# An adaLN block in fp32 on one core: the last keys and values folded ahead of the last queries, late statistics tile by tile, GpSimd's low rows between weights

## The chip, the core and the metric

One NeuronCore of a Trainium2 chip runs the whole program. The metric is the device time of one execution in microseconds (us); lower is better. TensorE (PE in the profile) multiplies matrices, VectorE (DVE), ScalarE (ACT) and GpSimd (POOL) work elementwise, SyncE (SP) issues most of the DMA transfers. Every engine runs its own list of instructions in order; they wait for one another by semaphores that the kernel sets by hand.

## What is computed

Four sequences of 1024 tokens with 512 features go through linear attention and a gated feed-forward layer with 4-bit weights, each with a scale, shift and gate from a condition vector:

```python
h = _layernorm(x) * (1 + ca) + sa
Q = elu(h @ wq.T + bq) + 1;  K = elu(h @ wk.T + bk) + 1;  V = h @ wv.T + bv     # 16 heads of 32
KV = einsum('bhsd,bhse->bhde', K, V);  K_sum = sum(K, axis=-2)
out = einsum('bhsd,bhde->bhse', Q, KV) / (einsum('bhsd,bhd->bhs', Q, K_sum)[..., None] + 1e-08)
x = x + ga * (out @ wo.T + bo)
h = _layernorm(x) * (1 + cb) + sb
y = einsum('bsi,hi->bsh', silu(h @ w_gate.T) * (h @ w_up.T), w_down)     # inner 1408, weights nibble * group scale
x = x + gb * y / sqrt(mean(y * y) + 1e-06)
```

## The kernel before

**Blocks.** The tokens are worked on in eight blocks of 512 (sequence e, half j), first all of attention, then all of the feed-forward part. Where precision asks for it, a matrix is kept as a high and a low part (hi, lo), and a product is then two or three matmuls (`split_matmul`, whose matmuls all carry line 114).

**Attention.** For a sequence b, TensorE projects keys and values tile by tile (128 tokens) and adds them up in `kv_heads`. When the last tile is in, VectorE makes of it the sums of the keys by head and the masked `kv_sb`: that is `finish_kv`, the fold. The queries come in four chunks k of 128 features; VectorE's `take_q` adds their two parts. The fold of sequence e is used while sequence e + 1 is projected: its transpose times wo, times the gate, is the matrix m; the queries, divided by their denominators, times m are the attention output, which `take_o` adds to x.

**The last sequence** has none behind it. Its outputs are made in `last_outputs`, one list for VectorE and one for TensorE: denominators for half 0, the transposed fold (`take_kv_t`), its product with wo, `last_make_m`, the spread reciprocals, `last_scale_q`, and `last_times_m`, with what is left of the block before (`times_m(b, e, 1, t)`) in between. Into the same lists goes the input of feed-forward block 0: TensorE turns four chunks c (`then["turn"](c)`), ScalarE scales and shifts them into two alternating buffers `h2_full` (`modulate_first`), and VectorE splits them into hi and lo (`split_first(c)`). ScalarE can fill a buffer again only when the chunk before last has been split, and two of TensorE's products with wo wait for chunks 2 and 3 to have left their banks.

**Late statistics.** The last three blocks of attention (`LAST_TILES`) get mean and squares from ScalarE: `last_mean(i, t)` and `last_square(i, t)`, with the semaphore `last_stat` counting both. The 1/sqrt chain on them (`last_chain`, steps 0 to 15 on tiny tiles) is spread over VectorE's instructions in feed-forward block 0; steps 13 to 15 write the results beside the three blocks, which SP then stores.

**The feed-forward part.** A block runs over 11 tiles f of 128 hidden features. One tile is one round: TensorE makes gate and up for four groups g of 128 input features (`gate_up`, 16 matmuls), and between them the down product (`down`, 12 matmuls) of the tile two rounds back (`LAG = 2`). ScalarE evicts group 0 (line 1672), VectorE scales and adds groups 1 to 3 (line 1799, six instructions a round). After group 1 VectorE multiplies silu(gate) by up of the tile before (`product`, line 1782), ScalarE copies it to `hid_hi` (line 1641) and GpSimd subtracts for `hid_lo` (line 1581); TensorE's `down` needs both. In rounds 4 to 7 the next block's input is turned (four transposes each), evicted twice by ScalarE and split by VectorE.

**Down weights in block 0.** They are unpacked once, tile by tile, in block 0: VectorE's `unpack(f)` (lines 1717 and 1720), GpSimd's `expand(f)`, which first makes `down_full` (line 1550), then waits for ScalarE's copy `down_w[:, f, 0]` (line 1599) and subtracts for the low part `down_w[:, f, 1]` (line 1553). In round f, `unpack(f + 2)` ends VectorE's round, and `expand(f + 2)` as a whole stands ahead of `hid_lo` of tile f on GpSimd.

**SP's queue.** `load_more` waits for the last attention product, issues the gate-up weights of tiles 4 to 10 and then `load_words(f)` (the packed down words and their scale) for tiles 2 to 5, each waiting for `down_full` of tile f - 2. Behind it stand the stores of the three late blocks, which wait for the chain, and then the words of the remaining tiles (`blocks`).

## Time and profile before

| | |
|---|---|
| three runs | 1119.53, 1117.47, 1116.90 us |
| their median | 1117.47 us |
| the profiled execution | 1117.46 us, span 1115.8 us |
| TensorE busy | 1047.6 us (94%) |
| VectorE busy | 838.4 us (75%) |
| ScalarE busy | 528.0 us (47%) |
| GpSimd busy | 229.2 us (21%) |
| mean granted clock of TensorE | 0.978 of full speed |

The span is what the profile covers; the execution's own time is 1.7 us longer. Attention takes the first 483 us, the feed-forward part the rest. "Busy" is an average over stages with different limits, so a stage must be read by itself: who stands, from when to when, and whose result ended it. In a timeline a value in square brackets is the time for which the engine had stood before the instruction, with what released it. Line numbers are those of the code above.

### The profile page before, as it was taken

The page shows a single profiled execution, that of the slowest core. Times are in us where ns is not written, and L with a number is a line of the kernel's source. Part 1 is how long each engine was busy: PE and PEld are TensorE (multiplying, and loading weights), DVE is VectorE, ACT ScalarE, POOL GpSimd, SP SyncE. Part 2 cuts the span into 40 slices and gives each one's busy share as a digit, 9 for nine tenths or more (in the row PEclk, how much of TensorE's full clock was granted, in tenths as well). Part 3 has the DMA queues.
Part 4 walks back from the last instruction along what each step waited for, and adds up shares of the span by engine and source line. Part 5 has one row for each costly group of instructions (what it writes and reads, how often), then busy time and mean ns, then how long its engine had stood idle before and what let it go on. Part 6 is the DMA issues. An engine that isn't in the chain of part 4 may idle for free. (4 is left out here: it accounts for less than half of the span.)

```text
span 1115.8 us, 16680 instructions
## 1 busy us (share of the span) xinstructions
PE 1047.6 (94%) x5668; PEld 805.2 (72%) x5668; DVE 838.4 (75%) x1544; ACT 528.0 (47%) x886; POOL 229.2 (21%) x193
## 2 busy tenths in 40 slices
PE   4988999999999998978999999999999999999994
PEld 2756768777787776536777787877877878878883
DVE  4555687887788858638977877868878878788785
ACT  4534543525252534345546455465364554653532
POOL 0000020400120012204431231321312313213131
PEclk9988999999999999988999999999999999999997
DMA  9505211412231214244301021030030210200203
GB/s 349 200 8 168 91 56 58 143 57 96 76 124 57 96 58 151 77 169 160 126 4 39 1 86 39 1 109 17 12 113 1 85 38 1 86 1 11 76 1 123
DMA packets 29897, 88.11 MB, mean 79 GB/s; under 512 B 5236, under 2 KB 6644, under 8 KB 24312
## 3 DMA queue, kind: packets, MB, share of 16 engines
q1 hardware_dynamic: 26840, 72.22, 19.2%
q10 hardware_dynamic: 1968, 7.56, 1.8%
q0 software_dynamic: 1008, 7.34, 1.6%
q8 instruction: 40, 0.66, 0.2%
q14 instruction: 41, 0.34, 0.1%
HBM read 64.48 MB, written 22.63 MB: 78 GB/s over the span
## 5 line engine op out<-in xcount | busy, mean ns | idle before, releaser
L1799 DVE SCALAR_TENSOR_TENSOR acc<-bank,scale,acc 128x512 f32<-128x512 f32 x528 | 369.9, 744 | 111.5 <-PE bank L114 98.7
L114 PE MATMUL bank<-h_hi,gu_w 128*128 128x512 f32 x704 | 285.8, 406 | 7.8 <-DVE acc L1799 5.0
L114 PE MATMUL bank<-h_lo,gu_w 128*128 128x512 f32 x704 | 278.7, 396 | 0.0
L114 PE MATMUL bank<-down_w,hid_hi 128*128 128x512 f32 x704 | 218.9, 392 | 7.2 <-POOL hid_lo L1581 7.2
L1581 POOL TENSOR_TENSOR hid_lo<-gate,hid_hi 128x512 fp32r<-128x512 f32 x88 | 114.1, 1296 | 388.7 <-ACT hid_hi L1641 388.7
L114 PEld LDWEIGHTS bank<-h_hi,gu_w 128*128 128x128 f32 x704 | 133.0, 189 | 49.8 <-ACT h_full L1617 9.9
L114 PEld LDWEIGHTS bank<-down_w,hid_hi 128*128 128x128 f32 x704 | 131.7, 188 | 40.7 <-issue 9.7
L114 PEld LDWEIGHTS bank<-h_lo,gu_w 128*128 128x128 f32 x704 | 133.4, 189 | 29.9 <-issue 0.2
L1641 ACT ACTIVATE hid_hi<-gate 128x512 fp32r<-128x512 f32 x88 | 55.7, 633 | 182.6 <-DVE gate L1782 180.0
L114 PE MATMUL bank<-down_w,hid_lo 128*128 128x512 f32 x352 | 139.4, 396 | 0.0
L1672 ACT ACTIVATE acc<-bank,scale 128x512 f32<-128x512 f32 x176 | 110.9, 682 | 9.2 <-PE bank L114 7.2
L571 ACT ACTIVATE k_sb<-k_in 128x512 f32<-128x512 f32 x32 | 20.3, 633 | 168.6 <-DVE k_in L747 168.5
L1636 ACT ACTIVATE gate<-acc 128x512 f32<-128x512 f32 x88 | 55.6, 631 | 93.7 <-DVE acc L1799 92.2
L525 POOL TENSOR_TENSOR x<-x,ga_bo 128x512 f32<-128x512 f32 x28 | 39.7, 1447 | 218.2 <-DVE x L708 208.1
L114 PEld LDWEIGHTS bank<-down_w,hid_lo 128*128 128x128 f32 x352 | 66.3, 188 | 14.0
L114 PE MATMUL bank<-wk_hi,h_hi 128*128 128x512 f32 x128 | 55.4, 432 | 6.3 <-DVE k_in L747 3.9
L1782 DVE TENSOR_TENSOR gate<-gate,acc 128x512 f32<-128x512 f32 x88 | 60.0, 682 | 0.0
L761 DVE TENSOR_TENSOR q_sb<-q_exp,q_sb 128x512 f32<-128x512 f32 x32 | 26.9, 842 | 34.9 <-ACT q_sb L592 34.9
L114 PE MATMUL bank<-wv_hi,h_hi 128*128 128x512 f32 x128 | 50.6, 396 | 2.0 <-DVE wv_lo L902 2.0
L114 PE MATMUL bank<-wk_lo,h_hi 128*128 128x512 f32 x128 | 51.6, 403 | 0.0
L114 PE MATMUL bank<-h_hi,wq_hi 128*128 128x512 f32 x128 | 51.4, 402 | 0.0
L114 PE MATMUL bank<-wk_hi,h_lo 128*128 128x512 f32 x128 | 51.4, 402 | 0.0
(186 smaller groups left out, 1631.7 us busy)
## 6 DMA issues: line engine op xcount, KB each, us to landing
x_in<-x_after_attention SPq DMA_DIRECT2D x8, 1028.0 KB, 4.8
x_res<-x_after_attention SPq DMA_DIRECT2D x8, 1028.0 KB, 6.4
x_in<-in_x SPq DMA_DIRECT2D x8, 1024.0 KB, 5.0
x<-in_x SPq DMA_DIRECT2D x7, 1024.0 KB, 6.6
out<-o_sb POOLq DMA_DIRECT2D x7, 1024.0 KB, 9.1
words<-in_gu_down_words SPq DMA_DIRECT2D x22, 256.0 KB, 2.6
gate_up_values<-words SPq DMA_DIRECT2D x22, 256.0 KB, 2.0
gu_w<-gate_up_values SPq DMA_DIRECT2D x11, 512.0 KB, 8.0
```

The source lines that it names most:

```text
L114: last = nc.tensor.matmul(out, stationary, moving, start=start_first and i == 0, stop=stop_last and i == len(parts) - 1)
L525: last = nc.gpsimd.tensor_tensor(tile[:, t, 0:D], tile[:, t, 0:D], ga_bo[:], ALU.add)
L571: nc.scalar.activation(k_sb[t % 3][:], k_in[:], ACT.Relu, scale=-1.0).then_inc(k_relu_ready, 1)
L761: nc.vector.tensor_tensor(q_sb[j][:, k, :], q_exp[k % 2][:], q_sb[j][:, k, :], ALU.add).then_inc(q_ready, 1)
L1581: nc.gpsimd.tensor_tensor(hid_lo[s][:], gate[s][:], hid_hi[s][:].bitcast(F32), ALU.subtract).then_inc(hid_ready, 1)
L1636: nc.scalar.activation(gate[s][:], acc[s][0][:], ACT.Silu).then_inc(silu_ready, 1)
L1641: nc.scalar.activation(hid_hi[s][:], gate[s][:], ACT.Copy).then_inc(hid_hi_ready, 1)
L1672: nc.scalar.activation(acc[s][u][:], part[u][:], ACT.Identity, scale=scale[:, u, f, 0:1]).then_inc(acc_first, 1)
L1782: nc.vector.tensor_tensor(gate[s][:], gate[s][:], acc[s][1][:], ALU.mult).then_inc(prod_ready, 1)
L1799: nc.vector.scalar_tensor_tensor(acc[s][u][:], part[(2 * g + u) % 4][:], scale[:, u, f, g:g + 1], acc[s][u][:], ALU.mult, ALU.add).then_in ...
```

## The change

It has four parts, all in the order of work; no instruction is added or taken away.

1. VectorE folds the last keys and values ahead of the last query chunk instead of behind it, and the first two `split_first`, which stood ahead of that chunk, go behind it: chunk 0 ahead of `take_kv_t`, chunk 1 behind it, chunks 2 and 3 together behind the first two `last_make_m`.
2. ScalarE takes mean and squares of one token tile after another instead of four means and then four squares. The chain starts in round 2 instead of round 1.
3. SP issues the words of tile 6 ahead of the three late stores too.
4. GpSimd's `expand` is cut in two: `expand_full(f + 2)`, then `hid_lo` of tile f, then `expand_low(f + 2)`.

```diff
@@ last_mean, last_square
-        n = 2 * TT * i + t
+        n = 2 * (TT * i + t)
...
-        n = 2 * TT * i + TT + t
-        act.wait_ge(last_stat, n - 1)
+        n = 2 * (TT * i + t) + 1
+        act.wait_ge(last_stat, n)
@@ attention, scalar
-                for t in range(TT):
-                    last_mean(act, 0, t)
-                for t in range(TT):
-                    last_square(act, 0, t)
-                then["start"]()
...
+                for i in range(len(LAST_TILES)):
+                    for t in range(TT - 1 if i == 2 else TT):
+                        last_mean(act, i, t)
+                        last_square(act, i, t)
+                    if i == 0:
+                        then["start"]()
@@ attention, vector
                 for k in range(KC):
-                    if k == KC - 1:
+                    if k == KC - 1 and next_in:
                         for c in range(2):
-                            split_h(*following(b, j), c) if next_in else then["split_first"](c)
+                            split_h(*following(b, j), c)
+                    elif k == KC - 1:
+                        finish_kv(b)
                     take_q(b, j, k)
...
         def last_outputs(e):
-            finish_kv(LAST)
-            then["split_first"](2)
+            then["split_first"](0)
             take_kv_t(LAST)
+            then["split_first"](1)
...
             last_take_o(e, 1, 1)
-            then["split_first"](3)
+            for c in range(2, KC):
+                then["split_first"](c)
@@ mlp, sync
-            for f in range(2, 6):
+            for f in range(2, 7):
                 load_words(f)
@@ mlp, gpsimd
-        def expand(f):
+        def expand_full(f):
...
+        def expand_low(f):
+
             pool.wait_ge(down_hi_ready, f + 1)
...
                 if first and f + 2 < FC:
-                    expand(f + 2)
+                    expand_full(f + 2)
...
                                         ALU.subtract).then_inc(hid_ready, 1)
+                if first and f + 2 < FC:
+                    expand_low(f + 2)
@@ mlp, scalar
                     att["last_mean"](act, 2, TT - 1)
-                    for t in range(TT):
-                        att["last_square"](act, 2, t)
+                    att["last_square"](act, 2, TT - 1)
@@ mlp, vector
-                        step = 6 * (f - 1) + 2 * (g - 1) + u
+                        step = 6 * (f - 2) + 2 * (g - 1) + u
```

On VectorE, from the third query chunk of the last block to the transposed fold, before (L761 is `take_q`, L724 to L737 the fold, L1769 and L1771 a split):

```order
L761 TENSOR_TENSOR q_sb1<-q_exp0,q_sb1 128x512
L1769 CAST h2_hi0<-h2_full0 128x512
L1771 TENSOR_TENSOR h2_lo0<-h2_full0,h2_hi0 128x512
L1769 CAST h2_hi0<-h2_full1 128x512
L1771 TENSOR_TENSOR h2_lo0<-h2_full1,h2_hi0 128x512
L761 TENSOR_TENSOR q_sb1<-q_exp1,q_sb1 128x512
L724 COPY k_sum<-bank4 128x4
L726 TENSOR_SCALAR k_sum_heads<-const_sb,k_sum 128x32 x4
L731 SCALAR_TENSOR_TENSOR kv_sb<-bv_all,k_sum,bank4 128x128 x4
L737 TENSOR_TENSOR kv_sb<-kv_sb,const_sb 128x128 x4
L1769 CAST h2_hi0<-h2_full0 128x512
```

and now:

```order
L756 TENSOR_TENSOR q_sb1<-q_exp0,q_sb1 128x512
L719 COPY k_sum<-bank4 128x4
L721 TENSOR_SCALAR k_sum_heads<-const_sb,k_sum 128x32 x4
L726 SCALAR_TENSOR_TENSOR kv_sb<-bv_all,k_sum,bank4 128x128 x4
L732 TENSOR_TENSOR kv_sb<-kv_sb,const_sb 128x128 x4
L756 TENSOR_TENSOR q_sb1<-q_exp1,q_sb1 128x512
L1772 CAST h2_hi0<-h2_full0 128x512
L1774 TENSOR_TENSOR h2_lo0<-h2_full0,h2_hi0 128x512
L854 COPY kv_t<-bank7 128x512
L1772 CAST h2_hi0<-h2_full1 128x512
L1774 TENSOR_TENSOR h2_lo0<-h2_full1,h2_hi0 128x512
```

Both splits have moved behind the last query chunk, one of them behind the copy of the transposed fold too.

On VectorE in round 1 of feed-forward block 0, before (L1799 accumulates, L1782 is the product, L383 to L404 are the chain on 12 columns):

```order
L1799 SCALAR_TENSOR_TENSOR acc10<-bank0,scale,acc10 128x512
L383 TENSOR_SCALAR last_work0<-last_stats 128x12
L1799 SCALAR_TENSOR_TENSOR acc11<-bank5,scale,acc11 128x512
L387 TENSOR_SCALAR last_work2<-last_work0 128x12
L388 TENSOR_SCALAR last_work1<-last_work0 128x12
L1782 TENSOR_TENSOR gate0<-gate0,acc01 128x512
L1799 SCALAR_TENSOR_TENSOR acc10<-bank1,scale,acc10 128x512
L391 TENSOR_SCALAR last_pair<-last_work1 128x12
```

and now:

```order
L1802 SCALAR_TENSOR_TENSOR acc10<-bank0,scale,acc10 128x512
L1802 SCALAR_TENSOR_TENSOR acc11<-bank5,scale,acc11 128x512
L1785 TENSOR_TENSOR gate0<-gate0,acc01 128x512
L1802 SCALAR_TENSOR_TENSOR acc10<-bank1,scale,acc10 128x512
L1802 SCALAR_TENSOR_TENSOR acc11<-bank4,scale,acc11 128x512
```

The chain's first six steps have left this round; they stand in the same places of round 2.

On GpSimd in rounds 1 and 2 of that block, before (L1550 makes `down_full`, L1553 the low part, L1581 is `hid_lo`):

```order
L1550 TENSOR_TENSOR down_full<-raw1,down_scale1 128x512
L1553 TENSOR_TENSOR down_w<-down_full,down_w 128x512
L1581 TENSOR_TENSOR hid_lo1<-gate1,hid_hi1 128x512
L1550 TENSOR_TENSOR down_full<-raw0,down_scale0 128x512
L1553 TENSOR_TENSOR down_w<-down_full,down_w 128x512
L1581 TENSOR_TENSOR hid_lo0<-gate0,hid_hi0 128x512
```

and now:

```order
L1548 TENSOR_TENSOR down_full<-raw1,down_scale1 128x512
L1583 TENSOR_TENSOR hid_lo1<-gate1,hid_hi1 128x512
L1554 TENSOR_TENSOR down_w<-down_full,down_w 128x512
L1548 TENSOR_TENSOR down_full<-raw0,down_scale0 128x512
L1583 TENSOR_TENSOR hid_lo0<-gate0,hid_hi0 128x512
L1554 TENSOR_TENSOR down_w<-down_full,down_w 128x512
```

`hid_lo` has moved ahead of the low part of the weight two tiles on.

## Rows read from the trace of the kernel before

**Rows 1.** Timeline of TensorE, 415 to 441: start us, us, engine, line, operation [idle before].

```profile
435.78 0.39 PE L114 MATMUL bank<-m_hi,qn_lo 128*128 128x512 f32 x1
439.45 1.08 PE L1190 MATMUL bank<-q_sb,k_sum_heads 128*32 128x128 f32 x32 [3.29 <-issue]
```

**Rows 2.** Timeline of VectorE, 432 to 453, same columns.

```profile
433.93 0.41 DVE L1769 CAST h_hi<-h_full 128x512 fp32r<-128x512 f32 x1
...
436.05 0.68 DVE L761 TENSOR_TENSOR q_sb<-q_exp,q_sb 128x512 f32<-128x512 f32 x1
...
439.27 0.42 DVE L1769 CAST h_hi<-h_full 128x512 fp32r<-128x512 f32 x1
...
450.88 0.69 DVE L794 TENSOR_TENSOR m_last<-bank,ga_all 128x512 f32<-128x512 f32 x1 [2.46 <-PE bank L1208]
```

**Rows 3.** Timeline of SP's queue, 400 to 575: when it issued transfers.

```profile
483.79 3.38 SPq L1489 DMA_DIRECT2D gu_w<-gate_up_values  x7
...
517.75 1.68 SPq L354 DMA_DIRECT2D x_after_attention<-x  x2
...
522.64 1.21 SPq L1475 DMA_DIRECT2D down_scale<-in_down_scales  x1
```

**Rows 4.** Timeline of VectorE, 485 to 531.

```profile
497.93 0.49 DVE L1717 TENSOR_SCALAR raw<-raw,shift_sb 128x512 int32<-128x512 int32 x1 [8.64 <-DMA down_scale<-in_down_scales]
...
500.86 0.68 DVE L1782 TENSOR_TENSOR gate<-gate,acc 128x512 f32<-128x512 f32 x1
...
502.86 1.27 DVE L400 TENSOR_TENSOR last_work<-last_pair 128x12 f32<-128x12 f32 x1
...
507.98 0.75 DVE L1799 SCALAR_TENSOR_TENSOR acc<-bank,scale,acc 128x512 f32<-128x512 f32 x1 [1.03 <-PE bank L114]
508.65 0.16 DVE L400 TENSOR_TENSOR last_work<-last_pair 128x12 f32<-128x12 f32 x1
...
529.69 0.56 DVE L1717 TENSOR_SCALAR raw<-raw,shift_sb 128x512 int32<-128x512 int32 x1 [0.70 <-DMA down_scale<-in_down_scales]
```

**Rows 5.** Timeline of TensorE, 499 to 506.

```profile
499.59 0.80 PE L114 MATMUL bank<-h_hi,gu_w 128*128 128x512 f32 x1 [4.76 <-DVE acc L1799]
...
503.34 0.63 PE L114 MATMUL bank<-h_hi,gu_w 128*128 128x512 f32 x1
503.77 0.63 PE L114 MATMUL bank<-h_lo,gu_w 128*128 128x512 f32 x1
505.48 0.76 PE L114 MATMUL bank<-down_w,hid_hi 128*128 128x512 f32 x1 [1.08 <-POOL hid_lo L1581]
```

**Rows 6.** Waits of TensorE, 500 to 570: total us, times, longest us.

```profile
PE bank L114 <- POOL hid_lo L1581: 5.8, 8, 1.3
```

**Rows 7.** Timeline of GpSimd, 500 to 506.

```profile
502.81 1.30 POOL L1553 TENSOR_TENSOR down_w<-down_full,down_w 128x512 fp32r<-128x512 f32 x1 [2.69 <-ACT down_w L1599]
504.06 1.27 POOL L1581 TENSOR_TENSOR hid_lo<-gate,hid_hi 128x512 fp32r<-128x512 f32 x1
```

**Rows 8.** Timeline of ScalarE, 500 to 503.

```profile
501.58 0.63 ACT L1641 ACTIVATE hid_hi<-gate 128x512 fp32r<-128x512 f32 x1 [8.30 <-DVE gate L1782]
```

**Rows 9.** Windows, one a round: length, busy of PE, PEld, DVE, ACT, POOL, then clock.

```profile
509.58:517.64 8.06, 7.96 (x35) 6.21 (x34) 7.81 (x17) 3.65 (x6) 3.72 (x3) 0.99 0.12 39
517.64:525.47 7.83, 6.49 (x30) 4.83 (x29) 6.74 (x13) 5.09 (x8) 3.71 (x3) 1.00 0.93 370
525.47:533.31 7.84, 7.34 (x33) 5.49 (x33) 6.33 (x11) 4.50 (x7) 4.09 (x3) 1.00 0.44 136
548.99:556.39 7.40, 6.90 (x30) 5.31 (x30) 7.02 (x12) 3.05 (x5) 4.09 (x3) 1.00 0.90 293
556.39:563.77 7.38, 6.70 (x30) 5.19 (x29) 6.51 (x10) 3.06 (x5) 3.70 (x3) 1.00 0.21 83
571.15:577.62 6.47, 6.47 (x30) 5.27 (x29) 4.65 (x8) 2.53 (x4) 1.29 (x1) 1.00 0.00 1
620.22:627.31 7.09, 7.09 (x33) 5.57 (x32) 5.34 (x9) 3.98 (x6) 1.30 (x1) 1.00 0.02 3
```

## What I predict, before the changed kernel has run

> **What bounds the kernel now.** I first read the granted clock and busy time in stretches, then the timelines of the five engines where attention hands over to the feed-forward part (430 to 580 us). Outside that stretch TensorE is the bound: a round of the feed-forward loop (one tile f of 128 hidden features for 512 tokens) lasts 6.47 us with all 6.47 busy, and 7.09 with all 7.09 busy where four transposes and their evictions are added [rows 9]. A microsecond is to be had only where TensorE idles ahead of that, and the change touches four such places.
>
> (a) TensorE has finished at 436.17 and starts the denominators at 439.45, 3.29 us later [rows 1]. They need the folded keys and values and the last query tile, both made by VectorE, and VectorE is busy with these and other jobs until then: at 439.27 it starts what comes behind the fold [rows 2].
>
> (b) VectorE stands 8.64 us, until 497.93, for the down scale of tile 2, which lies on SP's queue behind seven loads of 512 KB issued at 483.79, when the last attention product is done [rows 3, 4]. TensorE waits for that too (4.76 us, to 499.59) [rows 5].
>
> (c) From 499.59 TensorE runs at 1.2 GHz (its spacing is 0.43 us a matmul, 503.34 to 503.77) and idles 1.08 us at 505.48 for hid_lo [rows 5]. GpSimd had made the low half of a weight first (502.81, 1.30 us) and only then, at 504.06, hid_lo [rows 7]; ScalarE's hid_hi had started at 501.58 [rows 8]. VectorE in turn stands 1.03 us for TensorE, until 507.98 [rows 4].
>
> (d) In later rounds the same order shows: TensorE waits 5.8 us in eight waits for hid_lo between 500 and 570 us [rows 6], and rounds take 7.84, 7.40 and 7.38 us with TensorE busy for 7.34, 6.90 and 6.70 of them [rows 9]. I cut rounds at the product of gate and up (line 1782), which gives the windows their bounds: p1 = 500.86, p2 = 509.58, p3 = 517.64, p4 = 525.47, p5 = 533.31, p7 = 548.99, p8 = 556.39, p9 = 563.77, p10 = 571.15.
>
> **The change part by part.** All sums are made against the profiled execution, 1117.46 us with a span of 1115.8; the median of the three runs is 1117.47, so nothing is added between them.
>
> *Folding ahead of the last query.* Two splits of the first feed-forward input, 433.93 to 436.05, or 2.12 us [rows 2], leave the place ahead of the last query and the fold. Query and fold keep their 3.22 us (436.05 to 439.27, rows 2), so the last query ends at about 437.25 and TensorE starts at 437.35. It had been free since 436.17, so 2.1 us are gained. Where do the splits go? One follows the query, while TensorE does denominators and turns the fold; the other stands behind kv_t, and the third and fourth behind the first two m_last. VectorE had 2.46 us idle ahead of 450.88, where it waits for the product with wo [rows 2]; the 2.1 us of moved splits stand ahead of that and fit into it with 0.3 to spare. If that cover is short, I lose what is missing, at most 1 us. From there to 483.79 TensorE is without a gap, so the 2.1 us reach the loads of (b), which are issued as much sooner; as their landing is what VectorE waits for, place (b) moves along and its length stays. **Term A: -2.1 us.**
>
> *Statistics tile by tile.* Same instructions; ScalarE has one square instead of four after its first two evictions of the new part. That brings ScalarE's eviction for tile 1 forward, but (b) ends later and swallows it: nothing. It costs something only if the mean's result made the square behind it wait; ScalarE idles between tiles there, so nothing again.
>
> *Chain from the third step.* Round 1 loses six small steps. Two of them stood ahead of p1: VectorE needs from 497.93 an unpack (0.9 us) and two accumulations (1.3 us), so p1 comes at 500.1 instead of 500.86. From then on only TensorE counts: from 499.59 it has 4 + 4 + 3 + 2 = 13 matmuls up to the first result for round 2, at 0.43 us 5.6 us, with 0.3 for two refills and 0.2 until the result can be read, so 505.8 instead of 507.98, provided hid_lo is there at 504.6. It is: hid_hi starts 0.72 us after the product (501.58 against 500.86) and lasts 0.63 [rows 4, 8], hid_lo 1.27 [rows 7], so about 502.8. **Term B: -2.1 us at p2**, between -1.5 (one of the small refills larger) and -2.9 (the clock rises sooner).
>
> The steps come back in rounds 2 to 4. What they cost there is seen in L400 on 12 columns: 1.27 us at 502.86, beside GpSimd's 1.30 from 502.81, and 0.16 at 508.65 with GpSimd idle [rows 4, 7]. GpSimd still has its two instructions behind each product, now starting some 0.5 us sooner, so other steps are hit, not fewer. Round p2 to p3 (8.06 us, TensorE busy for 7.96, rows 9) is TensorE catching up and stays: 8.1. Round p3 to p4 (7.83, busy 6.49) I sum for VectorE: product 0.6, four accumulations 2.7, unpack 0.9, two accumulations 1.3, six small steps 0.5, is 6.0; with two or three hits of 0.6 to 1.2 it is 7.2 to 8.4, and I take 7.9. **Term C: +0.2 us**, from -1.3 to +0.8.
>
> The Trainium skill, GPSIMD Engine Reference, section "Key points", says that GpSimd shares its SBUF interfaces with VectorE and contends with VectorE instructions that have two SBUF inputs or use a two-port mode. The 1.27 us agree; by that rule each of the seven or so steps with two inputs left for rounds 2 to 4 could be hit and C would be near +2.
>
> *GpSimd's low rows between weights.* hid_lo is ready 1.3 us (one instruction, rows 7) sooner after each product, and TensorE waits for it some 0.6 us a round (5.8 us less the two longest, 1.08 and 1.3, over six; rows 5, 6), so the wait is gone and what is late next is TensorE itself: 7.09 us with transposes, 6.47 without [rows 9]. p4 to p7 are three rounds with transposes, 23.5 us, now 3 x 7.1 = 21.3: -2.2. p7 to p8, 7.40: TensorE alone would allow 6.6, but VectorE is busy for 7.02 of it [rows 9], so 6.9: -0.5. p8 to p10, 2 x 7.38 to 2 x 6.47: -1.8. The low half is needed a round later, and is late by one instruction: nothing. VectorE is the next limit: 6.33 us busy in the round from 525.47, 7.02 in that from 548.99 and 6.51 in that from 556.39 [rows 9]; GpSimd's pair ends some 0.5 us sooner behind the product, so what the unpack loses beside it shrinks rather than grows, and 7.1 and 6.5 just hold. **Term D: -4.5 us**, from -2.8 to -5.2.
>
> *SP's queue.* The words of tile 6 go ahead of the stores of the last three blocks, those of tile 7 stay behind. Before, the first store was issued at 517.75 and tile 6's scale landed at 529.69, for which VectorE stood 0.70 us [rows 3, 4]: 12 us after p3. The stores now follow p4, the scale of tile 7 lands at p4 + 12, and VectorE wants it at p4 + 7.1 + 3.4 = p4 + 10.5. It stands 1.5 us there, of which a round of 7.1 with 6.3 to 7.0 of work absorbs some 0.3. **Term E: +1.2 us**, from 0 to +1.8.
>
> **Sum:** -2.1 - 2.1 + 0.2 - 4.5 + 1.2 = -7.3 us, so 1117.46 - 7.3 = **1110.2 us**. Nothing after p10 changes: TensorE has no gap from there.
>
> **The rivals.**
> - *Clean gain.* Tile 7's scale comes in time and the clock rises a little sooner, since TensorE is kept busier after 499.59: E = 0, C = -1.3, D = -4.8, with A and B (-4.2) -10.3 us, 1107.2. For it: TensorE's idle 1.08 us is what stood within the low stretch. Against: SP's order. 0.22.
> - *VectorE takes over as the pace.* Small steps and unpacks meet GpSimd in every round, rounds p4 to p7 take 7.5 (-1.0), p7 to p8 7.1 (-0.3), the last two 6.6 (-1.5): D = -2.8, C = +0.9, E = +1.0, with A and B -5.1 us, 1112.4. For it: its 7.02 us of 7.40. Against: part of that is time beside GpSimd, which shrinks. 0.20.
> - *It doesn't do what it says.* hid_lo early is worth nothing because TensorE then waits for a VectorE accumulation instead: only A and a little of B, -3 us, 1114.5. 0.05.
> - *Slower: the clock stays low.* The 4.76 us gap ahead of 499.59 grows, by up to 2 us, since ScalarE lets the short burst ahead of it go sooner; behind the gap TensorE is granted 1.2 GHz. A round there costs 28 x (0.43 - 0.23) = 5.6 us more (0.23 is 6.47 over 28 matmuls, rows 9). It decides from 1.3 further rounds at that clock; at two, +11.2 - 7.3 = +3.9 us, 1121.4. Against: the burst after 499.59 is denser than before. 0.03.
> The Trainium skill, TensorE: Matmul & The Clock Gate, section "HAM oscillation", says that waits for DMA between bursts throttle the clock again; the 1.2 GHz spacing behind the 4.76 us wait agrees.
>
> **How the numbers follow.** The forecast has 0.50. The range is 1106.9 to 1113.1: it takes in the clean gain and VectorE's pace, and leaves out the last two rivals and the far ends of the terms. A measurement can tell some 0.3% (3.35 us) from no change: faster by more 0.91, within 0.06, slower 0.03.
>
> **What would show it.** A: TensorE's gap ahead of the denominators is 1.2 us and the first feed-forward matmul comes at 481.1. B: no wait for hid_lo at the first down product; the rounds' products at p1 = 498.0 and p2 = 505.4. C: L400 still far over 158 ns, now in rounds 2 and 3. D: TensorE's waits for hid_lo all but gone, rounds p8 to p10 of 6.5 us. E: VectorE stands over 1 us for the scale of tile 7. Wrong would be, above all, rounds of 7.5 us and more with VectorE without idle time, or a stretch at half clock longer than before.

## The result, and the profile after

| | before | changed |
|---|---|---|
| runs | 1119.53, 1117.47, 1116.90, 1121.75 us | 1105.47, 1103.23, 1105.98, 1106.89 us |
| median | 1118.50 us | 1105.72 us |
| profiled execution, its span | 1117.46 us, 1115.8 us | 1105.47 us, 1103.8 us |

The ratio is 0.9882, with a 95% interval of 0.9857 to 0.9907. The change gains 12.0 us in the profiled pair and 12.8 by medians, where 7.3 were forecast. The direction was right, the time lies below the range.

The head of the changed kernel's page (busy us, then tenths in 40 slices of the span):

```profile
span 1103.8 us, 16681 instructions
PE 1041.9 (94%) x5668; PEld 803.1 (73%) x5668; DVE 835.5 (76%) x1544; ACT 528.7 (48%) x886; POOL 228.9 (21%) x193
PEclk9999999999999999999999999999999999999998
```

No instruction has gone (5668 matmuls in both). TensorE's busy time falls from 1047.6 to 1041.9 us, at a mean granted clock of 0.986 instead of 0.978; the rest of the 12 us was waiting. Timeline of TensorE in the changed kernel, 430 to 496 (start us, us, engine, line, operation [idle before]):

```profile
432.63 0.47 PE L114 MATMUL bank<-m_hi,qn_hi 128*128 128x512 f32 x1
...
436.16 1.08 PE L1188 MATMUL bank<-q_sb,k_sum_heads 128*32 128x128 f32 x32 [0.53 <-issue]
...
479.90 0.80 PE L114 MATMUL bank<-h_hi,gu_w 128*128 128x512 f32 x1
...
487.49 0.50 PE L114 MATMUL bank<-h_hi,gu_w 128*128 128x512 f32 x1 [0.70 <-ACT acc L1676]
...
495.79 0.79 PE L114 MATMUL bank<-h_hi,gu_w 128*128 128x512 f32 x1 [6.99 <-DVE acc L1802]
```

The gap ahead of the denominators is 0.53 us in place of 3.29 [rows 1]; the long wait behind the first feed-forward work is still there and has grown to 6.99 us (4.76 ahead of 499.59 in rows 5). Timeline of VectorE in the changed kernel, 430 to 531, same columns:

```profile
434.14 1.12 DVE L726 SCALAR_TENSOR_TENSOR kv_sb<-bv_all,k_sum,bank 128x128 f32<-128x128 f32 x4
435.17 0.89 DVE L732 TENSOR_TENSOR kv_sb<-kv_sb,const_sb 128x128 f32<-128x128 f32 x4
435.98 0.68 DVE L756 TENSOR_TENSOR q_sb<-q_exp,q_sb 128x512 f32<-128x512 f32 x1
...
447.59 0.69 DVE L789 TENSOR_TENSOR m_last<-bank,ga_all 128x512 f32<-128x512 f32 x1 [0.56 <-PE bank L1206]
...
494.12 0.49 DVE L1720 TENSOR_SCALAR raw<-raw,shift_sb 128x512 int32<-128x512 int32 x1 [8.13 <-DMA down_scale<-in_down_scales]
...
496.31 0.68 DVE L1785 TENSOR_TENSOR gate<-gate,acc 128x512 f32<-128x512 f32 x1
...
501.61 0.70 DVE L383 TENSOR_SCALAR last_work<-last_stats 128x12 f32<-128x12 f32 x1
...
502.88 0.16 DVE L387 TENSOR_SCALAR last_work<-last_work 128x12 f32<-128x12 f32 x1
...
505.02 0.74 DVE L400 TENSOR_TENSOR last_work<-last_pair 128x12 f32<-128x12 f32 x1
...
516.40 0.75 DVE L1802 SCALAR_TENSOR_TENSOR acc<-bank,scale,acc 128x512 f32<-128x512 f32 x1 [0.27 <-PE bank L114]
...
519.32 0.16 DVE L395 COPY x<-last_pair 128x8 f32<-128x8 f32 x1
...
520.05 0.75 DVE L395 COPY x_last<-last_pair 128x8 f32<-128x8 f32 x1
...
530.39 0.49 DVE L1720 TENSOR_SCALAR raw<-raw,shift_sb 128x512 int32<-128x512 int32 x1 [1.64 <-DMA down_scale<-in_down_scales]
```

Three things are to be seen. The denominators start at 436.16, when the fold has ended (435.17 + 0.89) and the last query (435.98 + 0.68) has not. The cover behind the moved splits held: 0.56 us idle is left at 447.59, of 2.46 [rows 2]. And from 494.12 to 516.40 VectorE shows no wait at all. Timeline of GpSimd in the changed kernel, 495 to 506 (same columns):

```profile
497.73 1.29 POOL L1583 TENSOR_TENSOR hid_lo<-gate,hid_hi 128x512 fp32r<-128x512 f32 x1 [1.42 <-ACT hid_hi L1645]
498.97 1.31 POOL L1554 TENSOR_TENSOR down_w<-down_full,down_w 128x512 fp32r<-128x512 f32 x1
501.11 1.17 POOL L1548 TENSOR_TENSOR down_full<-raw,down_scale 128x512 f32<-128x512 f16 x1 [0.82 <-DVE raw L1723]
504.45 1.29 POOL L1583 TENSOR_TENSOR hid_lo<-gate,hid_hi 128x512 fp32r<-128x512 f32 x1 [2.17 <-ACT hid_hi L1645]
```

`hid_lo` now starts 1.42 us after the product (497.73 against 496.31), where it took 3.20 (504.06 against 500.86, rows 4, 7). All waits of TensorE in the changed kernel between 500 and 570 us (total, times, longest), beside 5.8 us in eight for `hid_lo` before [rows 6]:

```profile
PE bank L1851 <- ACT acc L1676: 1.1, 2, 0.9
PE bank L114 <- DVE acc L1802: 0.4, 1, 0.4
```

Windows of the changed kernel from product to product (columns as in rows 9): rounds 1 to 5, 6, and the last two before p10.

```profile
496.31:503.03 6.72, 6.72 (x25) 4.91 (x24) 6.69 (x14) 3.64 (x6) 3.72 (x3) 0.80 0.23 59
503.03:510.54 7.51, 7.08 (x30) 5.23 (x29) 7.48 (x17) 3.65 (x6) 3.70 (x3) 1.00 0.20 52
510.54:518.06 7.52, 6.61 (x30) 4.47 (x29) 7.21 (x18) 5.10 (x8) 3.71 (x3) 1.00 0.17 52
518.06:525.24 7.18, 6.99 (x32) 5.26 (x31) 6.81 (x15) 4.39 (x7) 4.10 (x3) 1.00 0.89 366
525.24:533.28 8.04, 8.04 (x37) 6.32 (x37) 6.26 (x12) 4.50 (x7) 4.20 (x3) 1.00 0.61 166
533.28:539.84 6.56, 6.49 (x30) 4.80 (x29) 6.53 (x12) 4.39 (x7) 4.10 (x3) 1.00 0.18 60
546.40:552.84 6.44, 6.44 (x29) 5.24 (x29) 6.02 (x11) 3.05 (x5) 3.72 (x3) 1.00 0.53 213
552.84:559.29 6.45, 6.45 (x30) 5.25 (x29) 4.64 (x8) 3.05 (x5) 2.56 (x2) 1.00 0.00 0
```

In rounds 1 to 3 VectorE fills the window (6.69 of 6.72, 7.48 of 7.51, 7.21 of 7.52), at the end TensorE does (6.44 of 6.44). In round 1, at a granted clock of 0.80, TensorE is busy throughout as well (6.72 of 6.72); which of the two is the pace there, warm_after shows below.

For all kernels below I cut the trace at the same instructions: `up` (first matmul of the last output product of the block before, 432.63 here), `den` (denominators), `ff` (first feed-forward matmul), `un2` (unpack of tile 2), and the products p1 to p10. Lengths of the pieces in each profiled execution, in us:

| kernel | up-den | den-ff | ff-un2 | un2-p1 | p1-p2 | p2-p3 | p3-p4 | p4-p10 |
|---|---|---|---|---|---|---|---|---|
| before | 6.29 | 43.74 | 14.74 | 2.93 | 8.72 | 8.06 | 7.83 | 45.68 |
| changed | 3.53 | 43.74 | 14.22 | 2.19 | 6.72 | 7.51 | 7.52 | 41.23 |
| fold_only | 2.94 | 43.75 | 14.80 | 2.94 | 8.72 | 8.05 | 7.83 | 45.65 |
| pool_only | 6.14 | 43.74 | 14.83 | 2.93 | 7.50 | 7.53 | 7.18 | 40.84 |
| chain_stats | 6.08 | 45.18 | 14.51 | 2.18 | 7.59 | 8.05 | 8.05 | 45.67 |
| chain_no_w6 | 6.25 | 46.58 | 14.09 | 2.18 | 8.79 | 8.09 | 8.05 | 53.36 |
| no_pool | 3.61 | 43.75 | 15.02 | 2.18 | 8.78 | 8.06 | 8.06 | 45.69 |
| words7 | 3.55 | 43.74 | 14.08 | 2.19 | 6.74 | 7.54 | 7.53 | 40.90 |
| warm_before | 6.32 | 45.35 | 14.00 | 2.94 | 8.71 | 8.79 | 7.82 | 45.66 |
| warm_after | 3.57 | 43.74 | 14.07 | 2.19 | 6.71 | 7.55 | 7.51 | 40.94 |
| fold_after_query | 5.29 | 45.25 | 14.50 | 2.19 | 6.70 | 7.54 | 7.51 | 41.26 |
| fill_fold_gap | 6.13 | 43.75 | 13.75 | 2.93 | 8.72 | 8.79 | 7.82 | 45.69 |
| words_early | 3.52 | 43.73 | 6.01 | 2.96 | 6.72 | 7.54 | 7.53 | 41.45 |
| chain_in_gap | 3.35 | 43.75 | 14.31 | 2.19 | 7.03 | 6.59 | 6.89 | 40.82 |
| early_gap | 3.59 | 43.74 | 8.99 | 2.18 | 7.23 | 7.19 | 6.89 | 40.80 |
| early_words7 | 3.45 | 43.74 | 6.01 | 2.95 | 6.72 | 7.54 | 7.53 | 40.97 |

`up` itself comes between 430.9 and 435.5 us from one execution to the next, upstream of every edit, and p10 to the end lasts 544.3 to 544.9 in all. The 12.0 us of the pair are therefore: 0.53 ahead of `up` and 0.14 behind p10, which are scatter; 2.76, 0 and 0.52 up to un2; 0.74 to p1; 2.00, 0.55 and 0.31 in rounds 1 to 3; 4.45 from p4 to p10.

### The profile page after: what moved, and what is told of

Its sections match the earlier page's. It is cut to its first block and busy times, and to the rows that moved or that the text cites. A ratio compares the mean times of both kernels' runs of the same rounds, so it can differ in the third digit from the quotient of the medians.

```text
span 1103.8 us, 16681 instructions
## 1 busy us (share of the span) xinstructions
PE 1041.9 (94%) x5668; PEld 803.1 (73%) x5668; DVE 835.5 (76%) x1544; ACT 528.7 (48%) x886; POOL 228.9 (21%) x193
## 5 line engine op out<-in xcount | busy, mean ns | idle before, releaser
L114 PE MATMUL bank<-wv_hi,h_lo 128*128 128x512 f32 x128 | 51.3, 400 | 0.0
```

The lines of the kernel that those rows point to most:

```text
L114: last = nc.tensor.matmul(out, stationary, moving, start=start_first and i == 0, stop=stop_last and i == len(parts) - 1)
```

## The experiments

Each run names its median, and its ratio to the kernel before as it ran beside it, with a 95% interval. Not all ran on the same chip, so kernels of different chips are compared by their ratios. `fold_only`, `pool_only` and `chain_stats` are the kernel before with one part of the change: part 1; part 4; parts 2 and 3. Kernels with "idle matmuls" compute the same and add only matmuls whose results are overwritten.

### One part at a time

> The kernel before with part 1 alone (fold ahead of the last query, splits behind it). Theory (terms add up): TensorE's first feed-forward matmul comes 2.1 us sooner by the moved splits, plus up to 0.6 us if the third query's add on VectorE (1.57 us before, beside GpSimd) gets clear of GpSimd; all of it reaches the end: -2 to -3 us. Rival (the gain of the changed kernel is mostly one of the clock, which needs all parts): the stretch at half clock stays 17 us long and the total moves by 2 us or less.

Measured: 1114.03 us, ratio 0.9945 (0.9927 to 0.9962). In the trace up to den shrinks by 3.35 us and nothing else moves: all later pieces are those of before. But by the ratio it gains 6.2 us (0.0055 x 1119.72, from 4.3 to 8.2), nearly twice what the trace holds, and far over the 2 to 3 us expected. (The two profiled executions differ by 5.4 us, but 2.3 of these lie ahead of `up`.) The two runs on the fold below take that up.

> The kernel before with part 4 alone (hid_lo ahead of the low half of the weight). Theory: TensorE's waits for hid_lo (7.2 us over the whole trace) nearly vanish; in rounds 2 and 3 VectorE is the pace with the chain's steps, so some 2 us of that are not gained: -4 to -6 us, and the stretch at half clock gets shorter since the 1.08 us pause within it is gone. Rival (hid_lo only replaces one wait by another on VectorE): under -2 us.

Measured: 1109.98 us, ratio 0.9927 (0.9897 to 0.9958). p4 to p10 takes 40.84 us, 4.84 less: term D, forecast at 4.5, and its rounds, 7.10, 7.09, 7.08, 6.66, 6.46 and 6.45, are the forecast ones within 0.25 us. What I had not put down to it: the three rounds from p1 to p4 shrink too, from 24.61 to 22.21.

> The kernel before with parts 2 and 3 alone (statistics by tile, chain from the third round, words of tile 6 ahead of the stores). Theory: the product of the first tile comes 0.8 us sooner and round 1 is shorter, but hid_lo still stands behind the low half, so TensorE's first down product gains only that: -0.5 to -2 us. Rival (VectorE is the pace in rounds 1 to 3, so every step taken out of round 1 counts in full and only the six that fall beyond round 3 matter): 0 to -1 us. VectorE stands some 1.5 us for the scale of tile 7.

Measured: 1118.68 us, ratio 0.9989 (0.9965 to 1.0013): no difference that can be told. p1 comes 0.75 us sooner after un2 as forecast, round 1 takes 7.59 in this trace, and round 3 gives back 0.22. By their ratios the parts alone are worth 6.2, 8.2 and 1.2 us, together 15.6, and the whole change 13.2; with these intervals that can be overlap or scatter.

### Parts left out of the change

```diff
@@ no_pool: the changed kernel, gpsimd
                     expand_full(f + 2)
+                    expand_low(f + 2)
...
-                if first and f + 2 < FC:
-                    expand_low(f + 2)
```

> The changed kernel with part 4 undone (low half ahead of hid_lo again). Theory: TensorE waits for hid_lo in nearly every round again; against the changed kernel +5 to +7 us. If the shorter stretch at half clock (6.8 us instead of 17) comes from part 4, it is long again here; if from the fold and the chain, it stays short.

Measured: 1113.38 us, ratio 0.9953 (0.9932 to 0.9974), 7.9 us behind the changed kernel by ratios (5 to 7 expected) and about that of the fold alone. p1 to p4 is 24.90 us, 0.29 more than before: without part 4, moving the chain gains 0.75 ahead of p1 and gives back 0.3. Round 1 is 8.78 here and in chain_no_w6 but 7.59 in chain_stats, which has the same instructions there. Windows from p1 to p2, of chain_stats and of no_pool:

```profile
501.01:508.60 7.59, 6.18 (x21) 4.21 (x20) 6.72 (x13) 3.64 (x6) 3.68 (x4) 0.82 0.20 55
```

```profile
496.72:505.50 8.78, 7.71 (x18) 5.12 (x17) 6.81 (x13) 3.64 (x6) 3.68 (x4) 0.51 0.32 81
```

With `hid_lo` late, the length of this round goes with the granted clock (0.82 against 0.51 of 2.4 GHz; 0.54 in chain_no_w6), and that differs from one execution to the next. So the low stretch is long again without part 4 here, but not in chain_stats: these traces don't tell which part shortens it.

```diff
@@ chain_no_w6: chain_stats, sync
-            for f in range(2, 7):
+            for f in range(2, 6):
...
-            for f in range(7, FC):
+            for f in range(6, FC):
```

> As the run with parts 2 and 3, but the words of tile 6 stay behind the three late stores. Theory: the stores now wait for the chain one round longer, the scale of tile 6 lands about 12 us after the fourth product while VectorE wants it at +3.4 us, so VectorE stands some 8 us there and the total is +5 to +8 us against the run with both. Rival (the gap is hidden as in the kernel before): no difference over 1 us.

Measured: 1126.61 us, ratio 1.0057 (1.0036 to 1.0078), 8 us above chain_stats. Timeline of VectorE in chain_no_w6, 510 to 560 (same columns):

```profile
540.58 0.49 DVE L1711 TENSOR_SCALAR raw<-raw,shift_sb 128x512 int32<-128x512 int32 x1 [7.71 <-DMA down_scale<-in_down_scales]
```

Starting the chain a round later holds up the three stores, and with them the words of tile 6 queued behind; the round p4 to p5 takes 15.08 us. That one line in SP's order is what lets the chain move at all.

```diff
@@ words7: the changed kernel, sync
-            for f in range(2, 7):
+            for f in range(2, 8):
...
-            for f in range(7, FC):
+            for f in range(8, FC):
```

> The changed kernel with the words of tile 7 also ahead of the late stores. Theory of the prediction (term E, +1.2 us): the 1.64 us wait of VectorE goes and 1 to 1.5 us are gained. Rival: TensorE works ahead while VectorE stands, and VectorE catches up in the next two rounds (6.56 us each), so nothing over 0.5 us is gained.

Measured: 1105.31 us, ratio 0.9888 (0.9853 to 0.9922), as the changed kernel. The wait of 1.64 us for the scale of tile 7 is gone, round p5 to p6 falls from 8.04 to 7.08, but the two behind it rise from 6.56 to 7.08 and 6.65: p4 to p10 gains 0.33 us. While VectorE stood in the changed kernel, TensorE had worked ahead (8.04 busy of 8.04), and VectorE caught up in the 6.56 that followed (6.53 busy). The rival held.

### Is it the clock?

Around un2 TensorE is granted half speed, 1.2 GHz [rows 5], for a shorter stretch in the changed kernel than before. To see whether that is the pace, idle matmuls go into TensorE's two waits around un2.

```diff
@@ warm_before and warm_after, tensor, ahead of gate_up
+                    if first and f == 1 and i >= 2:
+                        pe.wait_ge(att["o_read"], BATCH * JB * TT + 2)
+                        for _ in range(3 if i == 2 else 28):
+                            nc.tensor.matmul(y[3][:], gu_w[:, 0, 0, 0, :], h_hi[par][:, 0, :], start=True, stop=True)
```

(warm_before has 11 and 20 of them.)

> The kernel before, with 11 and 20 idle matmuls on TensorE in its two pauses of round 1 (into a bank that nothing uses yet), so that the granted clock stays at 2.4 GHz. Theory (the half clock cost the kernel before some time, as rounds 1 and 2 were TensorE's): the stretch at half clock goes and -2 to -4 us are gained. Rival (VectorE is the pace there, clock or not): within 1 us.

> The changed kernel with 3 and 28 idle matmuls in the same two pauses. Theory: VectorE works without a pause from the unpack of tile 2 to the fourth product, so TensorE's clock costs nothing here: within 0.5 us. Rival (the remaining 6.8 us at half clock still count): -1 to -2 us.

Measured: warm_before 1119.25 us, ratio 1.0014 (0.9992 to 1.0036); warm_after 1106.62, ratio 0.9901 (0.9866 to 0.9936): neither gains. Windows from un2 to p3 in warm_after:

```profile
494.94:497.13 2.19, 1.88 (x8) 1.05 (x6) 2.15 (x5) 0.00 (x0) 1.15 (x1) 1.00 0.02 6
497.13:503.84 6.71, 6.02 (x24) 4.09 (x24) 6.68 (x13) 3.65 (x6) 3.72 (x4) 1.00 0.21 59
503.84:511.39 7.55, 7.09 (x30) 5.11 (x29) 7.52 (x18) 3.65 (x6) 3.73 (x3) 1.00 0.17 52
```

At full clock throughout, the rounds are 6.71 and 7.55, as in the changed kernel at 0.80 (6.72, 7.51): there VectorE, full in both, is the pace. In warm_before the fall was only put off, to between p1 and p3:

```profile
501.68:510.39 8.71, 6.20 (x16) 4.14 (x17) 7.62 (x17) 3.64 (x6) 3.68 (x3) 0.72 0.24 52
510.39:519.18 8.79, 8.79 (x36) 7.05 (x35) 8.05 (x17) 3.65 (x6) 3.71 (x3) 0.88 0.11 38
```

Round 1 stays 8.71 at 0.72 instead of 0.50 of the clock, with TensorE busy for only 6.20 of it. So its length before was set by the order of VectorE and GpSimd, as pool_only, with GpSimd's order alone changed, also has it (7.50); in the next round, where TensorE has to catch up (8.79 busy of 8.79), the low clock did cost 0.7.

### The fold

```diff
@@ fold_after_query: the changed kernel, vector
-                    elif k == KC - 1:
-                        finish_kv(b)
                     take_q(b, j, k)
+                    if k == KC - 1 and not next_in:
+                        finish_kv(b)
```

> The changed kernel with the fold behind the last query chunk instead of ahead of it, the splits still behind both. Theory (the first denominators wait for the fold alone, so the last query chunk's 0.6 us count): TensorE's denominators start 0.6 us later after the last block's output product begins, 4.1 instead of 3.5 us. Rival (they wait for the last query chunk, as the prediction had it): no difference.

Measured: 1108.44 us, ratio 0.9887 (0.9856 to 0.9918). The denominators start 5.29 us after `up` instead of 3.53: 1.76 us later, where 0.6 were expected. Timelines of VectorE and TensorE in fold_after_query, 432 to 443:

```profile
436.10 0.69 DVE L756 TENSOR_TENSOR q_sb<-q_exp,q_sb 128x512 f32<-128x512 f32 x1 [1.00 <-ACT q_sb L592]
...
438.52 0.89 DVE L732 TENSOR_TENSOR kv_sb<-kv_sb,const_sb 128x128 f32<-128x128 f32 x4
```

```profile
439.51 1.94 PE L1188 MATMUL bank<-q_sb,k_sum_heads 128*32 128x128 f32 x32 [2.28 <-issue]
```

Moving the splits alone brings 1.00 us (6.29 to 5.29), not my 2.1: VectorE then stands 1.00 us for ScalarE's part of the last query chunk. The fold, put ahead of it, fills that wait, and the denominators need no more than the fold. The code says why: `last_denominators(0)` is half 0's and waits for the fold and for half 0's four query chunks (`q_ready` at `LAST * NC + KC`), while the last query chunk belongs to half 1. In this trace the clock then falls behind the gap, and den to ff takes 45.25 us instead of 43.74. Windows behind the start of the denominators, of fold_after_query and of the kernel before (the clock follows the five busy times):

```profile
439.50:441.50 2.00, 1.99 (x33) 1.62 (x34) 0.94 (x2) 0.78 (x1) 0.00 (x0) 0.50 0.40 110
441.50:446.00 4.50, 4.50 (x21) 3.90 (x22) 3.40 (x6) 1.59 (x4) 0.00 (x0) 0.86 0.39 126
```

```profile
439.50:441.50 2.00, 2.00 (x41) 1.80 (x42) 1.22 (x3) 0.00 (x0) 0.00 (x0) 1.00 0.36 124
```

The same fall stands in chain_stats (45.18), chain_no_w6 (46.58) and warm_before (45.35), in three of the five traces with the old fold and its gap of 3.1 to 3.3 us; in none of those with the new fold, with no gap over 1 us. Hence the last run on it, with the gap filled in the kernel before:

```diff
@@ fill_fold_gap: the kernel before, tensor, last_outputs
             times_m(b, e, 1, 0)
+            pe.wait_ge(q_ready, LAST * NC + KC + 3)
+            for _ in range(14):
+                nc.tensor.matmul(o_banks[1][:], m_hi[:, 0, 0:P], qn_hi[:, 0, :], start=True, stop=True)
             last_denominators(0)
```

> The kernel before with 14 extra matmuls (their results are overwritten) in TensorE's gap ahead of the last denominators, 3.3 us long; nothing else differs. Theory: part of the gain by medians that the traces do not hold is the clock. In three of five traces of kernels with the old fold (gap 3.3 us) TensorE's granted clock fell behind that gap and the stretch from the denominators to the first feed-forward matmul took 45.18, 46.58 and 45.35 us instead of 43.74; in no trace with the new fold (gap below 1 us) it did. Filled, the gap ends with the clock up: the stretch takes 43.7 us in the trace, and over several runs the time is 1 to 1.5 us below before (ratio 0.9987 to 0.9991). Rival: the fall comes from something else in this stretch; then the ratio is 1.000 or above, and the stretch can still take over 45 us.

Measured: 1115.62 us, ratio 0.9969 (0.9956 to 0.9983), with den to ff at 43.75. Work that computes nothing makes the kernel 3.5 us faster (1.9 to 4.9). With the 3.35 us of the fold's trace that makes 6.8, against 6.2 measured for the fold alone. The rival's 1.000 or above is ruled out. That the gain is the clock's is likely but not shown: the size does not fit my count, by which three falls in five of 1.4 to 2.8 us cost some 1.2 on average, and this trace does not hold the gain. Its profiled execution took 1117.40 us against 1117.46, and its round p2 to p3 8.79 at a granted clock of 0.88, where before took 8.06 at 0.99. Over all runs the mean granted clock is higher with the gap filled, 0.9815 against 0.979 (medians of 12 and of 17 runs); 0.0025 of 1116 us is 2.8 us, an estimate of what TensorE can gain by it, wherever in the program. Whether the falls behind the gap are more frequent than my few traces show, or the filling helps somewhere else too, stays open.

### What is left to gain

```diff
@@ words_early: the changed kernel, sync, load_more
+            for f in range(2, 4):
+                load_words(f)
             sp.wait_ge(att["o_product"], BATCH * JB * TT)
...
-            for f in range(2, 7):
+            for f in range(4, 7):
```

> The changed kernel with the words and scales of tiles 2 and 3 issued ahead of the wait for the last attention product, so that they don't land behind seven loads of 512 KB. Theory (that wait of VectorE, 8.1 us, is the largest left and moves the whole rest): round 1 starts some 7 to 8 us sooner, TensorE's 7 us pause goes, and with it the half clock; -7 to -8 us against the changed kernel. Rival (the words of tile 4 or the gate-up weights of tile 4 then come too late, as they land no sooner): half of it comes back, -3 to -4 us.

Measured: 1096.99 us (1095.53 to 1098.67), ratio 0.9789 (0.9770 to 0.9808): the fastest; against the changed kernel, which did not run beside it, 10.4 us less by the ratios and 8.7 by the medians. SP's queue and VectorE's timeline in words_early, 463 to 488:

```profile
463.87 0.43 SPq L1473 DMA_DIRECT2D down_scale<-in_down_scales  x1
...
467.18 0.43 SPq L1473 DMA_DIRECT2D down_scale<-in_down_scales  x1
480.87 3.20 SPq L1487 DMA_DIRECT2D gu_w<-gate_up_values  x7
```

```profile
486.28 0.48 DVE L1722 TENSOR_SCALAR raw<-raw,shift_sb 128x512 int32<-128x512 int32 x1
```

The words (256 KB) and the scale (128 KB) of a tile had stood behind seven loads of 512 KB; ahead of them they are long there, VectorE unpacks without a wait, and ff to un2 falls from 14.22 to 6.01; as un2 to p1 is 0.77 longer, the trace gains 7.4 us up to p1. The rival did not come: p1 to p4 and p4 to p10 stay within 0.3 us.

```diff
@@ chain_in_gap: the changed kernel, vector
-                        step = 6 * (f - 2) + 2 * (g - 1) + u
-                        if first and 0 <= step < att["LAST_CHAIN"]:
-                            att["last_chain"](dve, step)
...
+                if first and f == 0:
+                    for step in range(att["LAST_CHAIN"]):
+                        att["last_chain"](dve, step)
```

> The changed kernel with all 16 steps of the late chain ahead of the unpack of tile 2, in VectorE's wait for its scale. Theory (VectorE is the pace in rounds 1 to 4 and the steps there cost it 5.3 us, most of it beside GpSimd): rounds 2 and 3 fall from 7.5 to about 6.6 us and round 4 from 7.2 to 7.1, the wait for the scale of tile 7 goes: -2 to -3 us. Rival (TensorE at half clock is the pace there): within 1 us.

Measured: 1105.68 us, ratio 0.9868 (0.9849 to 0.9887). The 16 steps take 3.1 us (488.56 to 491.64) in VectorE's long wait at 0.17 us each, p1 to p4 falls by 1.24 us and p4 to p10 by 0.41, less than the 2 to 3 expected. By the ratios that is not to be told from the changed kernel. Rounds 2 and 3 fall by 0.92 and 0.63, which prices the small steps there; round 1 rises to 7.03:

```profile
499.06:506.09 7.03, 7.03 (x20) 5.02 (x19) 5.98 (x11) 3.64 (x6) 3.69 (x3) 0.59 0.18 57
```

With VectorE down to 5.98 us, TensorE at 0.59 of the clock is the pace of this round.

> Both: words of tiles 2 and 3 early and the chain in one piece ahead of the unpack of tile 2. Theory: the chain now stands on the path for its 2.6 to 3 us, since there is no wait to hide it, and gives back the 2 to 3 us that it takes from rounds 2 to 4: about as fast as the run with early words alone, within 1.5 us. Rival (both gains add): -9 to -11 us against the changed kernel.

Measured: 1100.54 us, ratio 0.9820 (0.9802 to 0.9838): both together, 3.5 us slower than words_early, where 1.5 at most were expected. Without the wait the chain lies on the path (ff to un2 8.99 against 6.01) and gives back only 0.78 ahead of p1, 0.48 up to p4 and 0.65 behind it. That is 1.1 us of the 3.5; in the profiled pair 2.2 more lie ahead of `up`, upstream of the edit, and no run explains them.

> The version with the words of tiles 2 and 3 ahead of SP's wait for the last attention product, and now the words of tile 7 ahead of the three late stores as well, so that all tiles' words but 8 to 10 are ahead of them. Theory: the one wait of VectorE for a scale that is left in those rounds (that of tile 7) goes, the round from p5 to p6 falls from 8.26 to about 7.1 us and the rounds behind it, in which TensorE had worked ahead, rise to 7.1 and 6.7; net -0.3 us against that version (ratio to before some 0.979), as in the changed kernel, where the same step was worth 0.33 us in the rounds. Rival: the wait is on the path here, since all stands 8 us earlier against the stores: -1 us and more (ratio 0.978).

Measured: 1098.97 us, ratio 0.9819 (0.9793 to 0.9845). In the trace p4 to p10 is 0.48 us shorter than in words_early, as the theory had it; by the ratios, taken on different chips, the two are not told apart.

## Why the prediction was too small

Each part gained where the prediction looked for it. What failed is who sets the pace: what the denominators wait for (A), TensorE as the pace of rounds 1 and 2 (B, C), and how much of a wait is lost (E).

**Part 1, A: -2.1 forecast, -2.76 measured.** The cover held and den to ff stayed at 43.74, as forecast. The step that failed is "they need the folded keys and values and the last query tile": the denominators started at 436.16, ahead of the last query chunk. The forecast length came near partly by luck: it also left out VectorE's wait for that chunk, so the moved splits are worth 1.00 us and the fold's new place 1.76 (fold_after_query). By ratios the part is worth about 6; that the rest is the clock, which no longer falls behind the gap, fill_fold_gap makes likely and no run shows. The prediction had the clock only as a risk at the wait further on. (The last query's end, "about 437.25", should read 437.15 by its own rows: 433.93 + 3.22. The term stays.)

**Part 2, statistics: 0 forecast.** ff to un2 was 14.22 against 14.74, but 13.75 to 15.02 over the kernels with the words in the old place, the unfolded ones too; I read it as scatter of a landing. No run tests part 2 alone.

**Part 2, B: -2.1 forecast, -2.74 measured**, 0.74 ahead of p1 (0.76 forecast), 2.00 in round 1. No wait for `hid_lo`, as forecast. What failed is the pace: "only TensorE counts", 13 matmuls at 0.43 us. Round 1 was 6.71 with TensorE at full clock too (warm_after), with VectorE busy for 6.68. And the 2.00 us are not the chain's alone: part 4 alone takes the round from 8.72 to 7.50 (pool_only), the chain without part 4 to 7.59, 8.78 or 8.79; only both together give 6.72.

**C: +0.2 forecast, -0.86 measured**, inside its bounds of -1.3 to +0.8. The step that failed is "TensorE catching up and stays: 8.1": with round 1 done sooner and `hid_lo` early, TensorE is busy for 7.08 of 7.51 and VectorE for 7.48. Round p3 to p4, which I had summed for VectorE at 7.9, took 7.52. (8.1 and 7.9 are only 0.1 over the 8.06 and 7.83 of before, not the 0.2 of the term.) The small steps did meet GpSimd (0.70, 0.74), as forecast. pool_only, which keeps the chain in round 1, has 7.53 and 7.18 there.

**Part 4, D: -4.5 forecast.** Alone it gave -4.84, with each round within 0.25 us of the forecast one. This was the step read best, though its gain in rounds 1 to 3, 2.40 us alone, was not counted for it.

**Part 3, E: +1.2 forecast, +0.33 measured.** VectorE stood 1.64 us (1.5 forecast), but of that not 0.3 but 1.3 was absorbed, by TensorE working ahead and VectorE catching up in two rounds of 6.56. D and E together, -4.45 against -3.3.

**The sum.** Of the 4.7 us missing, 0.66 are A's, 0.64 B's, 1.06 C's, 1.15 D's and E's, and 1.19 lie in pieces that scatter.

**The rivals.** The *clean gain* (1107.2) came nearest, and E was close to nothing, but by luck: tile 7's scale did not come in time, and the clock, which did rise sooner, is not what shortened the rounds (warm_after). *VectorE takes over*: it did in rounds 1 to 3, at a shorter length than I had for TensorE; from p6 to p8 it catches up (6.53 busy of 6.56), and from p8 TensorE is the pace. *It doesn't do what it says* falls with pool_only and *the clock stays low* with the 0.80 of round 1, although TensorE's gap did grow by 2.23 us, as it had said.

## What to carry to other kernels

Before costing a move by the gap ahead of a waiting instruction, read in the code which of its inputs it waits for: the one it does not need can be passed by, and its own wait filled. Where a wait for one transfer leads a stage, look at what is issued ahead of it on the same queue; here the place of two tiles' words and scales was worth 7.4 us between ff and p1, more than any part of the change. And after taking time out of one engine's wait, ask again who is the pace of the next round, and count an idle time of 1.6 us as lost only if the rounds behind it have no slack.

## What the hardware showed beyond expectation

**Small steps beside GpSimd.** In the changed kernel L383 on 12 columns takes 0.70 us at 501.61, with GpSimd at work from 501.11 for 1.17 us, and L387 takes 0.16 at 502.88, behind it. A COPY of 128x8 takes 0.16 us and then 0.75 at 520.05. In chain_in_gap, with GpSimd idle, 12-column steps take 0.17. So steps with one input in SBUF were stretched as well as those with two. Each stretched step ends when GpSimd's instruction does: L383 at 502.31 and `down_full` at 502.28, L400 at 505.76 and `hid_lo` at 505.74, the COPY at 520.80 and `hid_lo` (519.48, 1.29 us) at 520.77; before, L400 at 504.13 and GpSimd at 504.11 [rows 4, 7]. What such a step costs is therefore what is left of GpSimd's instruction when it starts, not a fixed price. The Trainium skill, VectorE: DVE Perf Modes, section "What auto-detection actually checks", lets an instruction with a single source and a destination in SBUF take a mode with two ports, if their outermost dimensions are both even or equal. By the rule cited in the prediction that would place these among the stretched ones; the traces do not show the mode.

**A clock that falls behind a gap of 2.3 to 3.3 us in some executions.** TensorE had run without a pause up to the gap; behind it the granted clock was 0.50 for 2 us in fold_after_query and 1.00 in the kernel before, and den to ff was longer in four of the six traces with such a gap. One profile of a kernel therefore need not show this cost; it takes several runs side by side.

**A low clock that costs nothing, and one that does.** Round 1 of the changed kernel ran at 0.80 and of warm_after at 1.00, and lasted 6.72 and 6.71 us, with VectorE as the pace. In chain_in_gap, where VectorE has less to do, it ran at 0.59 and lasted 7.03.
